# Attention scores as products over 64 rows, keys without zero blocks, four constant loads

### What does this kernel compute?

```python
def layer_norm(x): return (x - mean(x)) / sqrt(var(x) + 1e-5)

def attn_a(x):                       # linear attention, causal; H = 64
    q, k, v = phi(x @ W_q), phi(x @ W_k), x @ W_v            # phi = elu + 1
    S_t, z_t = sum over s <= t of k_s v_s^T, of k_s
    return (q_t S_t / max(z_t . q_t, 1e-6)) @ W_o

def attn_layer(x, Wqkv, q_scale, k_scale, Wo):               # 16 heads of 64
    q, k, v = split(x @ Wqkv)
    q, k = l2norm(q) * q_scale, l2norm(k) * k_scale           # per head
    q, k = rotary(q) * scale, rotary(k) / scale
    # windows of 32 tokens: each sees itself and the 32 before
    sim = einsum('bhwie,bhwje->bhwij', q_windows, k_two_windows) * 8.0
    attn = softmax(where(mask, -max, sim))
    return einsum('bhwij,bhwje->bhwie', attn, v_two_windows) @ Wo

def ffn_layer(x, g, bln, W1, b1, W2, b2):
    a, gate = split((layer_norm(x) * g + bln) @ W1 + b1)      # 2 x 341
    return a * gelu(gate) @ W2 + b2

def stack(x):
    for i in range(6):
        x = attn_layer(shift_tokens(x), Wqkv[i], ..., Wo[i]) + x
        x = ffn_layer(shift_tokens(x), ...) + x
    return x

def attn_b(x):        # 16 heads of 64, the same windows, no rotary, each head
    ...               # times sigmoid(x @ W_gates + b_gates); rms_norm first

def reference(x, ...):               # x: 8 x 256 x 128, float32
    x = x + attn_a(layer_norm(x))
    x = x + stack(layer_norm(x))
    x = x + attn_b(layer_norm(x))
    return x + stack(layer_norm(x))  # the same six layers again
```

### Which lines change?

The scores of one head are one product over its 64 rows: even heads use rows 0 to 63, odd heads rows 64 to 127, so each matmul of 128 columns becomes two of 64 columns that write different PSUM banks. Bank 0 holds the even heads and bank 1 the odd ones; the maximum over either waits for both halves of the scores, and the host puts values, output weights and gates in this order. The key tile loses its zero blocks, so one ScalarE copy of 128 partitions replaces two of 64, and the zeroing by GpSimd goes. The two loads of constants become four: what the first norm and the linear attention need comes ahead of the rest. The lists of the engines are reordered: in TensorE's, both parts of the scores come ahead of the feed-forward's first product, and the second half of the value projection comes behind it. In VectorE's and GpSimd's, some sums of the rotary products move ahead of the key norms. Products on idle data (`keep_busy`) are added at the first transposes and in the last unit.

```diff
@@ scores, values, transposes (TensorE) @@
                 t = n % TILES
                 pe.wait_ge(tp_drained, TP * n + b + 3)
+
+
                 for c in range(4 * b, 4 * b + 4):
-                    out = sc[b][:, (c % 4) * 2 * CTX:(c % 4 + 1) * 2 * CTX].rearrange("p (e j) -> p e j", e=2)
                     for w in range(WINS):
                         k1 = t * 128 + (w + 1) * WIN
                         k0 = max(k1 - CTX, 0)
-                        last = pe.matmul(out[w * WIN:(w + 1) * WIN, :, CTX - (k1 - k0):],
-                                         qT[:, c, w * WIN:(w + 1) * WIN], kT[:, c, :, k0:k1],
-                                         start=False, stop=True, skip_group_check=True)
+                        for e in range(2):
+                            r = slice(DH * e, DH * (e + 1))
+                            last = pe.matmul(sc[e][w * WIN:(w + 1) * WIN, (c + 1) * CTX - (k1 - k0):(c + 1) * CTX],
+                                             qT[r, c, w * WIN:(w + 1) * WIN], kT[r, c, k0:k1],
+                                             start=False, stop=True, skip_group_check=True)
                 last.then_inc(sc_filled, 1)
             @for_units(ALL_UNITS)
             def values(m, b):
                 t = m % TILES
+                if m == UNITS - 1:
+                    keep_busy((20, 4)[b])
                 pe.wait_ge(v_set, 2 * (m + 1))
                 pe.wait_ge(own_placed, 2 * m + b + 1)
                 pe.wait_ge(before_placed, 2 * m + b + 1)
             @for_units(ALL_UNITS)
             def transpose_qk(n, j):
                 if is_ffn(n):
+                    if n == 0 and j == 0:
+                        keep_busy(10)
                     pe.wait_ge(rot_done, 4 * ffn_unit(n) + j + 1)
                 else:
                     pe.wait_ge(b_taken, 4 * (n - B_UNITS[0]) + j + 1)
...
@@ norm_both, mid_var (TensorE) @@
                 last.then_inc(both_vars, 1)
                 keep_busy(5)
                 pe.wait_ge(both_steps, BOTH_STEPS * (k + 1))
+                pe.wait_ge(ident_in, 16)
                 for t in range(TILES):
                     last = pe.matmul(tile(pv_spreads, t), both_rstd[:, t:t + 1].to_broadcast([128, 128]), spreader,
                                      start=True, stop=True, skip_group_check=True)
...
             @for_units(FFN_UNITS)
             def mid_var(m):
                 norm_var(("ffn", m))
+                if m == UNITS - 1:
+                    keep_busy(5)
             @for_units(FFN_UNITS)
             def mid_spread(m):
...
@@ TensorE, order of one step @@
                         keep_busy((5, 2)[i - 1])
             for step in STEPS:
+                out_proj(step - 3, 0)
+                out_proj(step - 3, 1)
+                transpose_qk(step - 2, 0)
+                project_v(step - 2, 0)
+                transpose_qk(step - 2, 1)
+                mid_centre(step - 3)
+                transpose_qk(step - 2, 2)
+                scores_mask(step - 2, 1)
+                mid_var(step - 3)
+                scores_mask(step - 2, 0)
+                scores(step - 2, 0)
+                transpose_qk(step - 2, 3)
+                mid_spread(step - 3)
+                scores(step - 2, 1)
+                ffn_hidden(step - 3, 1)
+                ffn_hidden(step - 3, 0)
+                project_v(step - 2, 1)
+                ffn_out(step - 3)
+                between_stacks(step - 3, 0)
+                between_stacks(step - 3, 1)
                 between_stacks(step - 3, 2)
                 project_qk(step - 1, 0)
                 project_qk(step - 1, 1)
+                between_stacks(step - 3, 3)
                 project_qk(step - 1, 2)
                 values(step - 2, 0)
                 project_qk(step - 1, 3)
-                between_stacks(step - 3, 3)
                 values(step - 2, 1)
-                out_proj(step - 2, 0)
-                out_proj(step - 2, 1)
-                transpose_qk(step - 1, 0)
-                transpose_qk(step - 1, 1)
-                mid_centre(step - 2)
-                project_v(step - 1, 0)
-                mid_var(step - 2)
-                scores_mask(step - 1, 0)
-                scores_mask(step - 1, 1)
-                transpose_qk(step - 1, 2)
-                project_v(step - 1, 1)
-                mid_spread(step - 2)
-                scores(step - 1, 0)
-                ffn_hidden(step - 2, 1)
-                transpose_qk(step - 1, 3)
-                ffn_hidden(step - 2, 0)
-                scores(step - 1, 1)
-                ffn_out(step - 2)
-                between_stacks(step - 2, 0)
-                between_stacks(step - 2, 1)
         @block.scalar
         def _(act):
@@ ScalarE: drain_qk, order of one step @@
                 if j >= 2:
                     act.activation(qT[:, c:c + 4, :], src, ACT.Copy).then_inc(tp_drained, 1)
                 else:
-                    for e in range(2):
-                        r = slice(DH * e, DH * (e + 1))
-                        last = act.activation(kT[r, c:c + 4, e, t * 128:(t + 1) * 128], src[r], ACT.Copy)
-                    last.then_inc(tp_drained, 1)
+                    act.activation(kT[:, c:c + 4, t * 128:(t + 1) * 128], src, ACT.Copy).then_inc(tp_drained, 1)
             @for_units(ALL_UNITS)
             def exps(n, b):
...
             for step in STEPS:
                 take_qk(step - 1, 3)
-                set_mid(step - 2)
-                between_stacks(step - 3, 1)
-                mid_squares(step - 2)
-                drain_qk(step - 1, 0)
-                drain_qk(step - 1, 1)
-                drain_qk(step - 1, 2)
-                take_v(step - 1, 0)
+                drain_qk(step - 1, 3)
                 gelu(step - 2, 0)
-                drain_qk(step - 1, 3)
                 gelu(step - 2, 1)
                 gelu(step - 2, 2)
                 exps(step - 1, 0)
                 between_stacks(step - 2, 0)
                 exps(step - 1, 1)
                 take_v(step - 1, 1)
+                take_squares(step, 0)
                 take_qk(step, 0)
-                take_squares(step, 0)
+                take_squares(step, 1)
                 place_before(step - 1, 0)
+                take_squares(step, 2)
                 take_qk(step, 1)
-                take_squares(step, 1)
                 place_before(step - 1, 1)
-                take_squares(step, 2)
                 outputs(step - 1, 0)
+                between_stacks(step - 2, 1)
                 take_squares(step, 3)
                 take_qk(step, 2)
                 outputs(step - 1, 1)
+                set_mid(step - 1)
+                drain_qk(step, 0)
+                take_v(step, 0)
+                drain_qk(step, 1)
+                mid_squares(step - 1)
+                drain_qk(step, 2)
         @block.vector
         def _(dve):
...
@@ VectorE: scores_max, start, order of one step @@
             @for_units(ALL_UNITS)
             def scores_max(n, b):
-                dve.wait_ge(sc_filled, 2 * n + b + 1)
+                dve.wait_ge(sc_filled, 2 * n + 2)
                 wait(dve, sc_less, 2 * (n - 1) + b + 1)
                 dve.tensor_reduce(mx[:, b * HALF:(b + 1) * HALF], by_head(sc[b][:, :]), AX_X,
                                   ALU.max).then_inc(sc_max, 1)
...
             both_roots(0)
             dve.tensor_tensor(a_in[:, :], both_cen[:, :], pv_spreads, ALU.mult).then_inc(a_in_set, TILES)
             dve.wait_ge(late_in, 16)
+            linear_attention()
+            dve.wait_ge(ident_in, 16)
             dve.tensor_copy(identb[:, :], ident).then_inc(halved, 1)
+            dve.wait_ge(rest_in, 16)
             dve.tensor_copy(maskb[:, :, :], mask.rearrange("p (t c) -> p t c", t=TILES)).then_inc(halved, 1)
-            linear_attention()
             dve.wait_ge(a_ymul, 2)
-            dve.wait_ge(zeroed, 5)
+            dve.wait_ge(zeroed, 4)
             both_roots(1)
             for dst, c, x, by in ((x_in[0:64, 0:T], *both(both_cen)[:1], *both(pv_spreads)[:1], 1),
...
                         norm_scale_shifted(("n2", m), m % TILES)
             for step in STEPS:
+                ffn_gated(step - 2, 2)
+                scores_less_max(step - 1, 1)
+                weight_sums(step - 1, 0)
+                between_stacks(step - 2, 0)
+                between_stacks(step - 2, 1)
                 invert_sums(step - 1, 0)
+                between_stacks(step - 2, 2)
                 weight_sums(step - 1, 1)
+                between_stacks(step - 2, 3)
                 invert_sums(step - 1, 1)
                 transpose_weights(step - 1, 0)
                 turn(step, 0)
+                sum_squares(step, 0)
                 transpose_weights(step - 1, 1)
-                sum_squares(step, 0)
+                sum_squares(step, 1)
                 turn(step, 1)
-                sum_squares(step, 1)
...
+                turn(step, 2)
...
+                between_stacks(step - 2, 4)
+                sum_squares(step, 2)
...
```

(85 more changed lines are left out.)

### What does the profiler show before the change?

The page is one execution under the profiler, slowest core; times in us unless marked ns, Lnnn a source line. Parts: engine busy times, 40 slices in busy tenths (PEclk is TensorE's granted clock), DMA queues, the critical chain, the costliest instruction groups (busy, mean ns, idle before and its releaser), DMA issues.

```text
span 622.8 us, 14390 instructions; the slowest of 8 cores (618.1 to 622.8 us)
## 1 busy us (share of the span) xinstructions
PE 536.3 (86%) x5083; PEld 354.7 (57%) x5083; DVE 477.6 (77%) x1262; ACT 433.8 (70%) x850; POOL 368.8 (59%) x471
## 2 busy tenths in 40 slices
PE   6877898899889988988977888998898899889955
PEld 3424575566556655754744645755565567557554
DVE  2468889888888888896245798888889888888842
ACT  1135877977787788776755659778877877797762
POOL 6256577558656955773131765595578558655930
PEclk8878999999999999999999999999999999999968
DMA  8600123022032220210301320230321212100000
GB/s 242 221 2 19 51 69 103 2 99 74 2 104 68 68 67 39 70 68 2 105 10 58 106 68 2 69 104 1 104 70 37 75 63 69 36 2 3 1 7 4
DMA packets 6119, 36.78 MB, mean 59 GB/s; under 512 B 672, under 2 KB 928, under 8 KB 2592
## 3 DMA queue, kind: packets, MB, share of 16 engines
q1 hardware_dynamic: 6048, 35.86, 17.6%
HBM read 35.73 MB, written 0.13 MB: 58 GB/s over the span
## 4 chain that ended last, share of the span: by engine, by line
PE 45%; ACT 15%; POOL 14%; DVE 14%; issue 9%; DMA 2%; POOLq 0%; ACTq 0%; DVEq 0%; SPq 0%
PE tp L454 7%; PE pj L441 6%; POOL dense L1224 6%; PE sc L480 5%; ACT L725 5%; PE pj L428 5%; PE mm L533 4%; ACT pr L725 4%; POOL rot L1237 4%; PE mm L547 3%; DVE sums L1009 3%; DVE turned L986 3%; PE pv L510 3%; POOL rot L1246 3%; DVE prT L1031 2%
## 5 line engine op out<-in xcount | busy, mean ns | idle before, releaser
L1211 POOL TENSOR_TENSOR pr<-pr,rs 128x512 f32<-128x512 f32 x52 | 54.0, 1042 | 190.2 <-DVE rs L1023 190.2
L428 PE MATMUL pj<-attn_w,x_in 128*128 128x512 f32 x192 | 108.6, 654 | 48.0 <-DVE turned L986 25.9
L1237 POOL TENSOR_TENSOR rot<-turned 128x512 f32<-128x512 f32 x96 | 121.1, 1271 | 18.9 <-DVE turned L986 15.9
L986 DVE TENSOR_TENSOR turned<-pj,tabs 128x1024 f32<-128x1024 f32 x96 | 116.3, 1211 | 4.8 <-ACT sq L694 3.0
L1246 POOL TENSOR_TENSOR rot<-rot,rn 128x512 f32<-128x512 f32 x96 | 99.1, 1042 | 10.7 <-DVE rn L847 7.0
L1224 POOL COPY dense<-prT 32x256 f32<-32x256 f32 x208 | 81.8, 393 | 9.6
L428 PEld LDWEIGHTS pj<-attn_w,x_in 128*128 128x128 f32 x192 | 29.5, 192 | 96.6 <-DVE turned L986 51.6
L694 ACT ACTIVATE sq<-pj 128x512 f32<-128x512 f32 x96 | 57.4, 598 | 24.9 <-PE pj L428 23.7
L737 ACT ACTIVATE dense<-prT 32x256 f32<-32x256 f32 x156 | 64.6, 414 | 7.2 <-DVE prT L1031 5.3
L454 PE MATMUL tp<-early_sb,rot 128*128 128x128 f32 x416 | 62.8, 278 | 6.5 <-POOL rot L1246 6.4
L717 ACT ACTIVATE kT<-tp 64x512 f32<-64x512 f32 x104 | 61.2, 589 | 7.4 <-PE tp L454 6.2
(11 more groups left out here) (158 smaller groups left out, 970.5 us busy)
## 6 DMA issues: line engine op xcount, KB each, us to landing
attn_w<-attn_w SPq DMA_DIRECT2D x26, 1024.0 KB, 5.2
ffn_w<-ffn_w SPq DMA_DIRECT2D x12, 533.0 KB, 3.4
late_sb<-late SPq DMA_DIRECT2D x1, 1547.5 KB, 10.6
early_sb<-early SPq DMA_DIRECT2D x1, 321.0 KB, 3.2
out<-out_sb SPq DMA_DIRECT2D x2, 64.0 KB, 1.6
```

Of the source, the lines that this page charges most:

```text
L428: pe.matmul(pj[j % 2][:, :], x, w_qk(layer)[:, j * 512:(j + 1) * 512], start=True, stop=True).then_inc(pj_filled, 1)
L986: dve.tensor_tensor(turned[:, j, :, :].rearrange("p k (h c) -> p k h c", c=DH), by_head(pj[j % 2][:, :]).unsqueeze(1).to_broadcast([128, 2 ...
L1237: pool.tensor_tensor(dst, by_cos, by_sin[:, :, ::-1, :], ALU.add).then_inc(added, 1)
```

### What were the times without the change?

| What | Value |
|---|---|
| median of 3 runs | 622.98 us (621.20 to 623.11) |
| the profiled execution, its own time | 624.64 us |
| its span on the slowest core (core 5) | 622.8 us (all cores 618.1 to 622.8) |
| busy share: TensorE, VectorE, ScalarE, GpSimd | 86%, 77%, 70%, 59% |
| TensorE busy, 200 to 222 us (steady state) | 19.90 of 22 us, granted clock 1.00 |
| TensorE busy, 600 to 612 us (last unit) | 8.63 of 12 us, granted clock 0.67 |
| TensorE busy, 10 to 20 us (linear attention) | 8.17 of 10 us, granted clock 0.66 |

### What did the forecast say?

TensorE was taken to bound the kernel, busy 19.90 of 22 us in the steady state. Gains of 5 (units) + 2.5 (load) + 3 (last unit) + 1 (first unit) = 11.5 us gave 611.5 us, range 595 to 630.

### Faster or slower?

Run time went up by 3.5%.

The changed kernel takes 643.72 us (median; 642.94 to 645.12) against 622.32 us in the same series: a ratio of 1.035, interval 1.0327 to 1.0373. It is slower by 21.4 us, where 11.5 us less had been forecast.

What follows compares the result with a forecast made beforehand.

Steps and rivals of the forecast that it cites:

- TensorE bounds, and the price of the scores on it decides: Steady state: TensorE busy 19.90 of 22 us; half a unit's scores go from 1.08 us to 0.9 us if array halves overlap.
- The second half right behind the last transpose gives back about 0.2 us: In each unit: the scores' second part stands right behind the last transpose and its eviction, which gives back about 0.2 us.
- the terms, 0.35 less 0.2: Per unit: some 0.35 us gained by the split scores, about 0.2 us given back; stated net 0.2 us, 5 us in 26 units.
- The key evictions save 1.2 us of ScalarE, little of it on the path: Key evictions fall from four to two, saving 1.2 of 2.40 us of ScalarE, little on the path, since TensorE works meanwhile.
- The ends gain 6.5 us: Start and end of the kernel: earlier constants and idle products gain 6.5 us outside the steady units.
- the load 2.5: Linear attention: input ready at 9.00 us, first product waits for the load until 11.83; needed constants first save 2.5 us.
- the last unit 3: Last unit: values run at the lower clock; idle products ahead bring back about 3 us there and in norm and feed-forward.
- the first unit 1: First unit: it has a similar dip to the last unit's, and gives 1 us.
- The other way, 644 us: Scores: halves do not overlap, each instruction keeps 34 ns; 28 us lost against 6.5 gained gives 644 us; slower 0.22.

### Why was the prediction wrong?

The main cause: the new lists put the last transpose, its eviction and the second half of the scores ahead of the feed-forward's first product on TensorE, 2.2 us that the kernel before ran under cover of GELU and a table load. A steady step (from one unit's first projection to the next unit's, inside the two stacks) grew from 21.40 to 22.33 us, 16.8 us in 18 steps. Three quarters of the second half's products left out made the changed kernel 17.2 us faster and the kernel before 1.5 us. Up to 6.1 of the 17.2 us are gaps of TensorE that went with the cut; in the steps that hold no gap, 0.34 of the 0.49 us cut counts, and in the kernel before 0.1 of 0.66. So this piece, off the path before, is on it now. For the transpose and its eviction this is read from the timeline; no run moved them.

- *TensorE bounds, and the price of the scores on it decides.* Half right, and what misled. Half a unit's scores fell from 1.08 to 0.84 us (0.9 us had been estimated), 0.48 us in a unit. With the old scores and their key evictions in the new lists the kernel took 671.92 us, so there the split saves 28.2 us. But where the scores stand in the list decides more than what they cost.
- *The second half right behind the last transpose gives back about 0.2 us.* This is the step that failed. Only the wait for the eviction was priced (0.47 us in the trace). The piece itself, its transpose and its eviction also moved ahead of GELU, the table load, the exponential and the next projection, which follow one another. A gain of 0.2 us in a unit had been forecast (the terms, 0.35 less 0.2, leave 0.15, and 4 us in 26 units instead of 5); a steady step lost 0.93 us, 0.7 of it also where there is no gap.
- *What both maxima wait for had no price.* The two row halves of the array write different banks, so a bank holds even or odd heads and both maxima wait for both halves of the scores. With the split in the old lists the kernel took 667.82 us: the gated products stood behind the waiting maximum, the feed-forward's end waited 1.40 us for them, and the granted clock fell to 0.54 in the projection behind. The split is slow in the old lists, the new lists are slow with the old scores, and together they are still 21.4 us behind.
- *The key evictions save 1.2 us of ScalarE, little of it on the path.* Not so in the new lists: with the old scores and the longer copies put back, the norm's square came late and TensorE waited 0.95 us for it in a step.
- *The ends gain 6.5 us (the load 2.5, the last unit 3, the first unit 1).* The traced cores show 4.7 us up to the first projection and 2.5 us behind the last one, but the agreement in the sum is luck. The last unit came near its 3 us: from its projection to the end the time fell by 2.3 to 2.7 us on every core. At the start the slowest core of before was unusually late; the median of the eight cores reached the linear attention 1.0 us earlier and the first projection 1.1 us earlier (27.7 and 26.6 us). The gain in the first unit did not come: the first two steps took 45.0 us instead of 43.1 on the slowest cores, with a granted clock of 0.62 from 48 to 57 us where the slowest core of before had 0.89, and at the third unit's first projection the median core was 1.1 us behind the kernel before.
- *Gaps of TensorE had no term.* The slowest core of the changed kernel stands 6.7 us in gaps for which the profile shows no wait, that of the kernel before none. On their slowest cores, the kernels of this document with 6777 or more matmul instructions have 2.8 to 8.6 us of them, those with at most 5538 have 0 to 0.6 us. What opens them is not shown.
- *The other way, 644 us, because each instruction keeps its 34 ns.* The time came out there (643.72 us), the mechanism did not: 64 instructions in 0.84 us are 13 ns each. As short ones do not otherwise shrink with their columns (38 ns at 32 columns, in the values of the window before), the halves of the array overlap, as far as these rows tell. The Trainium skill ("TensorE: Matmul & The Clock Gate", "Part 3: Packing small matmuls — row/col tiling") states that matmuls placed on different tiles of the array can run concurrently; this trace agrees, with its 13 ns.

A first explanation after the result also fell: that GpSimd's packed work set the unit, as the chain that ended last suggested with its 35%. A product of GpSimd cut from 8 heads to 1 changed 643.72 to 641.99 us, within the uncertainty, since TensorE's own list was packed to the same point. Two things stay open, as no run was made on them: what opens the gaps of TensorE, and how the 7.6 us lost in the five steps around attention B (the layer between the two stacks) divide. On the slowest core 4.8 us of gaps lie there, and the granted clock fell to 0.72 (346 to 352 us) and 0.54 (366 to 373 us); another core, at 1.00 throughout these steps and with 2.8 us of gaps, took 119.8 us, 3.4 us more than the kernel before.

### What carries over to other kernels?

When a cheaper form of a product needs all its parts before the next stage can start, price the new order, not the product: ask which long latencies (here GELU, a table load of 1.28 us and the exponential) ran beside the old piece, and what now stands ahead of them. A piece belongs in the shadow of such a latency, not in front of it. To see whether a piece is on the path, cut it in both kernels: the same cut was worth 17.2 us in one and 1.5 us in the other, while the chain that ended last named an engine whose shortening gained nothing that could be told. Then look at single steps too: a cut takes more away than its piece (here gaps of up to 6.1 us), and a regular step without them showed 0.34 us against 0.1. And compare the median core at the start, not only the slowest: a gain of 4.7 us there was 1.1 us on the median core.

### What did the runs show of the hardware?

Matmul instructions over 64 rows and 32 columns of weights, streaming 64 columns and alternating between the two row halves, went through at 13 ns each (64 in 0.84 us), where 16 that stream 32 columns over all 128 rows took 0.61 us, 38 ns each, in the kernel before. The Trainium skill ("TensorE: Matmul & The Clock Gate", "Back-to-back issue gap") gives about 25 ns as the issue floor of isolated matmuls of up to 64 columns; the alternating ones here are below it, and the measurement decides. With idle products ahead of them the granted clock in the last unit was 1.00 (2.4 GHz; 620 to 632 us) where the kernel before had a mean of 0.67 (600 to 612 us), and the values took 1.09 us instead of 1.98; no run left these idle products out alone. Idle products at the first transposes came with no such gain: from 48 to 57 us, behind them, five cores of the changed kernel were granted 0.62 and three 0.81, the cores of the kernel before 0.81 to 1.00.
